# VectorE merges q with the softmax shift at the start of each tile, in place of GpSimd

**Profiler page.** How to read it: one execution, slowest core, us unless ns; L and a number is a source line. 1 busy time by engine, 2 the same in 40 slices (tenths; PEclk the granted TensorE clock), 3 DMA queues, 4 the chain that set the end, 5 groups by cost and what they waited for, 6 DMA issues and landing times.

```text
span 1220.1 us, 27447 instructions; the slowest of 8 cores (1213.2 to 1220.1 us)
## 1 busy us (share of the span) xinstructions
PE 1164.8 (95%) x10183; PEld 897.2 (74%) x10204; DVE 773.0 (63%) x1108; ACT 442.5 (36%) x721; POOL 278.5 (23%) x448
## 2 busy tenths in 40 slices
PE   2799999999999999999999999999999999999995
PEld 1677868888888888867777666767799976555553
DVE  0800025969594973646766877887655536889994
ACT  0011101111111110067777777777711100546745
POOL 6100011111111112022131132131110013666661
PEclk9899999999999999999999999999999999999998
DMA  9999999999999998022234144342585055668966
GB/s 140 166 169 169 171 165 164 151 167 169 171 167 169 168 169 164 18 68 70 60 97 104 52 102 107 71 117 70 104 135 87 14 99 135 212 231 252 316 236 207
DMA packets 87858, 170.96 MB, mean 140 GB/s; under 512 B 14512, under 2 KB 41392, under 8 KB 87472
## 3 DMA queue, kind: packets, MB, share of 16 engines
q0 software_dynamic: 24192, 89.26, 46.0%
q1 hardware_dynamic: 63536, 79.95, 21.6%
HBM read 209.14 MB, written 49.28 MB: 212 GB/s over the span
## 4 chain that ended last, share of the span: by engine, by line
PE 77%; DVE 10%; DMA 5%; issue 4%; ACT 1%; POOL 1%; DVEq 0%; another core or an unknown queue 0%; ACTq 0%; POOLq 0%; SPq 0%
PE pF L700 50%; PE pF L881 7%; DMA xT<-xt 4%; PE pS L743 4%; PE pF L695 3%; PE pN L902 2%; PE pS L759 2%; PE pM L902 2%; PE pN L775 1%; DVE sq L1231 1%; DVE x L1188 1%; PE pS L923 1%; DVE wr L1088 1%; PE pN L719 1%; PE pM L719 1%
## 5 line engine op out<-in xcount | busy, mean ns | idle before, releaser
L700 PE MATMUL pF<-w,xT 128*128 128x256 bf16 x6656 | 770.7, 275 | 32.8 <-DVE w L1070 12.9
L700 PEld LDWEIGHTS pF<-w,xT 128*128 128x128 bf16 x6656 | 640.7, 98 | 146.7 <-issue 71.3
L976 ACT ACTIVATE p<-pS 128x1024 bf16<-128x1024 f32 x256 | 248.0, 1020 | 136.9 <-PE pS L759 111.0
L1105 DVE TENSOR_REDUCE wqk<-wqs 128x64 bf16<-128x2048 bf16 x64 | 144.0, 2280 | 165.5 <-DMA wqs<-wq 165.4
L956 ACT ACTIVATE za<-pF 128x256 bf16<-128x256 f32 x112 | 42.9, 383 | 362.4 <-PE pF L700 362.4
L1079 DVE TENSOR_REDUCE wr<-w 128x64 bf16<-128x2048 bf16 x36 | 130.7, 3651 | 0.1
L564 POOL TENSOR_TENSOR row<-tm,row 128x512 bf16<-128x512 f32 x96 | 110.9, 1156 | 85.8 <-DVE tm L1394 75.9
L881 PE MATMUL pF<-w,xT 128*128 128x512 bf16 x512 | 125.3, 379 | 0.2
L57 POOL DMA_DIRECT2D wqs<-wq x64 | 33.9, 531 | 251.1 <-DVE wqk L1105 245.0
L881 PEld LDWEIGHTS pF<-w,xT 128*128 128x128 bf16 x512 | 50.0, 98 | 55.2
L416 POOL DMA_DIRECT2D w<-wt x60 | 32.5, 556 | 213.0 <-PE pF L700 89.3
(11 more groups left out here) (140 smaller groups left out, 898.1 us busy)
## 6 DMA issues: line engine op xcount, KB each, us to landing
w<-wt POOLq DMA_DIRECT2D x64, 512.0 KB, 13.5
wqs<-wq POOLq DMA_DIRECT2D x64, 512.0 KB, 10.9
y<-y SPq DMA_DIRECT2D x80, 256.0 KB, 5.2
xT<-xt POOLq DMA_DIRECT2D x32, 512.0 KB, 80.3
qe<-qd SPq DMA_DIRECT2D x32, 512.0 KB, 3.6
y<-yo SPq DMA_DIRECT2D x48, 256.0 KB, 2.7
z<-za SPq DMA_DIRECT2D x112, 64.0 KB, 9.1
row<-z SPq DMA_DIRECT2D x16, 448.0 KB, 6.0
```

Of the source, the lines that this page charges most:

```text
L700: ins = te.matmul(out[:, 0:HW], xT[:, t, c, :], W[SLOT[h]][:, c, :], start=(c == 0), stop=(kind == "z" and c == NCH - 1))
L976: s_ex.inc(sc.activation(PB[n % 4][:, x * 1024:x * 1024 + 1024], pS[x], AF.Exp, scale=SCALE_Q))
L1105: s_wqr.inc(v.reduce_sum(m["wqk"][:, at_q:at_q + 64], src, axis=AX.X))
```

**Old kernel.**

| what | before |
|---|---|
| median of three runs | 1223.97 us |
| the profiled execution's own time | 1221.62 us |
| its span on the slowest core | 1220.1 us |
| TensorE matmul busy | 1164.8 us (95%) |
| VectorE busy | 773.0 us (63%) |
| ScalarE busy | 442.5 us (36%) |
| GpSimd busy | 278.5 us (23%) |
| from 700 to 800 us: TensorE, VectorE, GpSimd busy | 97.19, 79.97, 26.03 of 100 us |
| granted TensorE clock, 500 to 900 us | 1.00 |

**Reference program.**

```python
scores = einsum('bsdh,bse->bsde', q, k) * scale
p = softmax(scores, axis=-1)
o = einsum('bsde,bse->bsd', p, v)
x = layernorm(x + broadcast(o))
x = layernorm(x + ffn(x))          # x @ base_W.T + base_b + routed low-rank part
```

**Modification.**

`merge` is taken out of GpSimd's loop, which goes on with `km`. VectorE calls `prep` in place of `bounds` and `shift`, at the same place: `prep` has the same five instructions and then two multiplications of the shift with a mask (tq0, tq1) and two instructions that each multiply q by a mask and add (QM). The wait for the earlier `q_out` goes with it, and the wait of `shift` for the earlier merge falls away.

```diff
-                def merge(a):
-                    q_ = qk[:, a, 0:128]
-                    if a >= 2:
-                        g.wait_ge(s_qm.h, 2 * a)
-                    s_pp.inc(g.tensor_scalar(out=m["ql"], in0=q_, scalar1=low_, scalar2=None,
-                                             op0=ALU.mult))
-                    s_pp.inc(g.tensor_scalar(out=m["qh"], in0=q_, scalar1=high_, scalar2=None,
-                                             op0=ALU.mult))
-                    g.wait_ge(s_sh.h, a)
...
-                    s_qm.inc(g.tensor_tensor(QM[0], m["ql"], m["tq0"], ALU.add))
-                    s_qm.inc(g.tensor_tensor(QM[1], m["qh"], m["tq1"], ALU.add))
...
                     if a + 1 < T:
-                        merge(a + 1)
                         km(a + 1)
...
                     put(v.tensor_scalar(out=m["tq1"], in0=m["nmsw"], scalar1=low_, scalar2=None,
                                         op0=ALU.mult))
                     own()
+                    if a >= 1:
+                        v.wait_ge(s_qd[0].h, 16 * a)
+                        v.wait_ge(s_qd[1].h, 16 * a)
                     s_qm.inc(v.scalar_tensor_tensor(QM[0], q_, low_, m["tq0"], ALU.mult, ALU.add))
                     s_qm.inc(v.scalar_tensor_tensor(QM[1], q_, high_, m["tq1"], ALU.mult, ALU.add))
...
                     if a + 1 < T:
-                        bounds(a + 1)
-                        shift(a + 1)
+                        prep(a + 1)
                     if a >= 2:
                         variance(a - 2)
```

**After the run.** The edit cost 1.2% of the run time.

The kernel became slower: 1239.12 us, median of four runs, against 1223.94 us for the kernel before beside it; the ratio is 1.0119 with a 95% interval from 1.0104 to 1.0134, or 14.6 us. One of the four runs (1340.58 us) fell on a disturbed die and is not in the ratio; the median without it is 1238.56 us.

A forecast was written before the change was run, and what follows sets the result against it. TensorE was taken to bound most attention tiles, VectorE's chain those after weight sums. Eight tile starts of 1.24 us, 9.9 us, less a little for idle GpSimd, gave 1233.5 us, range 1228.5 to 1237.5 us.

The forecast's parts named there:

- the tiles with idle time: Attention tiles without weight sums: VectorE sits 3.02 us before its first division, so the longer tile start is absorbed there.
- the other tiles: Attention tiles following weight sums: the added VectorE time goes straight into TensorE's wait, and later VectorE idle time returns nothing.
- The eight others: Eight tile starts, 682 to 846 us, with the short 0.66 us wait; together they pay 8 x 1.24 = 9.9 us.
- 1.24 us for a tile start: Extra VectorE time per tile start from the four added instructions, read in tile 0: 1.18 + 0.26 - 0.20 us.
- The small deduction for an idle GpSimd: A little taken off the summed loss because VectorE would run beside an idle GpSimd; no separate size given.
- The way to no loss that the prediction named: VectorE's extract and neighbours speed up without GpSimd's six instructions, winning back 1.24 us; kernel stays at 1224 us; within 0.5%: 14%.

**Why the prediction was wrong.**

The main cause of the measured loss is what was forecast: four VectorE instructions were put ahead of the extract that TensorE waits for, at tile starts where VectorE had no time to spare, nine times 1.32 us or 11.9 us in all. Moved some 3.9 us later in the same stream, behind the first division where VectorE idles for 1.26 us, the very same instructions cost nothing that could be measured (ratio 1.0008, 0.9998 to 1.0019). With only the two shorter ones at the old place the attention, from its first transpose to its last, lost 4.4 us in place of 13 to 15 us. The forecast of 1233.5 us fell short of 1239.12 us because the sum was too small: eight tile starts of 1.24 us less a small deduction, 9.5 us, where the ratio gives 14.6 us. Four terms of the sum were mis-sized, and the largest had been put at nothing: what TensorE's clock costs behind a longer wait, 1.6 to 3.2 us a core.

- **That the tiles with idle time absorb the work** was right. There VectorE's wait ahead of its first division went from 3.02 us to 1.6 to 2.1 us, and these tiles kept their length.
- **That the other tiles pay in full, with nothing won back later in the tile**, was right: the early one grew by 1.31 us, the time that was put in, and TensorE's waits for the extract went from 3.4 us to 15.5 us on one core.
- **"The eight others" was one too few.** The prediction counted tile starts from 682 us on. At 549 us, behind two weight sums of an earlier head, VectorE already had the short wait of 0.66 us. Nine starts pay: 1.3 us missed.
- **1.24 us for a tile start was read from tile 0**, where `prep` has no store to wait for. In the loop, with the two added waits, the first QM instruction's idle time is 0.24 us and not 0.11 us, and the time from the shuffle to the next part of the tile grows by 1.39 us; less the 0.07 us that the shuffle wins, a start costs 1.32 us. Over nine starts that is another 0.7 us.
- **The small deduction for an idle GpSimd** had no ground: with the merge moved to the idle gap and GpSimd just as idle, the attention was 0.4 us longer than before, not shorter. The way to no loss that the prediction named, an extract that gets faster without GpSimd's instructions beside it, did not come about: its multiplication took 1.08 us before and 1.07 us after, in the mean of all cores, and its reduction 0.69 us in both.

The sum is then 9 x 1.32 = 11.9 us, and for the clock 1.6 us, or 2.5 to 3.2 us on a core with two such tiles: 13.5 us, or 14.4 to 15.1 us, for an attention that grew by 13.2 to 14.8 us. The 14.6 us of the ratio lie within that. The profiled executions differ by more, 16.9 us between their slowest cores: 14.6 us of that lie in the attention, 3.0 us in its later start (537.0 and 540.0 us), and 0.7 us were won behind it. What sets the start, which scatters by some five microseconds from core to core, stays open; a second profile of the changed kernel, with starts at 530 to 534 us, shows no delay by the change.

**What to carry to other kernels.**

Work on an engine with idle time is free only at the place where the idle time is: look at what is behind the new instructions in the stream and who waits for it, tile kind by tile kind over the whole loop, not in the stretch that happened to be open. Between a result that another engine stands for and the next wait of one's own there can be a gap of the right size; here a move by some four microseconds took away all but 0.4 us of the attention's 13 to 15 us. And where the engine that stands is TensorE, the price of a wait can be more than its length, so look at the granted clock behind it.

**What the runs showed of the hardware.**

A wait of about two microseconds in an otherwise full TensorE stream can bring the clock to half, but does not always. On core 2 of the changed kernel the wait of 2.23 us was followed by matmuls at 0.50, and the next tile's wait of 1.73 us by none; on core 0 a wait of 1.74 us was followed by them. In two profiles of the changed kernel each core showed one or two such stretches among its eight waits in a row of 1.2 to 2.3 us, 21 in 128 waits. With the waits filled, or shortened to 1.2 us and less by leaving half of the added work out, no core showed one.

Ten matmuls ahead of each of these eight waits, into a region that is overwritten anyway, kept the clock at 1.00 and made the kernel faster than without them: ratio 1.0089 against 1.0126, each to the kernel before on the same chip.

Waits between short VectorE instructions were not free. After the shuffle the next instruction came 0.20 us later without a wait on it and 0.40 us later with one; in front of the first QM instruction, with two more waits that had long been met, the idle time was 0.24 us, and 0.11 us in tile 0 without them. The Trainium skill ("VectorE: DVE Perf Modes", section "The DRAIN you can't avoid") has a semaphore after each of eight copies at no cost; here, with instructions of 0.25 to 0.35 us and the one behind the wait reading what the one before it wrote, the measurement differs.
